# A two-layer graph network on one core: layer 0 gathers rows without a score column, and VectorE makes that column from the gathered rows

## The chip, the core and the metric

One core of a Trainium2 chip. The metric is device time in microseconds of one launch. The kernel before takes 2037.82 us, the median of 3 runs (2037.50 to 2038.42).

## The reference

Two layers of graph attention over 6250 nodes and 106250 edges sorted by target node, 128 features, then a residual and a layer norm. Cut to what matters:

```python
h = x
for l in range(2):
    hh = h @ W[l]
    rh = r_h @ Wr[l]                                  # r_h: one row of 128 for each edge
    hs = hh[src]
    e = hs @ a[:d] + (hh @ a[d:2 * d])[dst] + rh @ a[2 * d:]
    e = where(e > 0, e, 0.01 * e)
    alpha = segment_softmax(e, dst)
    agg = segment_sum(alpha[:, None] * (hs + rh), dst)
    h = relu(agg + hh @ Loop[l])
out = layernorm(x + h)
```

The term `hs @ a[:d]` is a number for each source node: the node's row of `h` times one vector, `W[l] @ a[:d]`. The kernel calls this vector `rider_vec` and the number the row's rider. Below it is called the source score.

## The kernel before, in words

The edges are cut into 64 groups of 1664 edges, 13 tiles of 128. Four of them are "dense": their source rows come from a node table held in SBUF, by matmuls. The other 60 are "gathered", and each layer passes over them in order, in 5 turns of 12 steps. Group n below is the n-th gathered group, 1 to 60 in layer 0 and 61 to 120 in layer 1. In each turn one dense group is scored (late steps) and the one of the turn before is summed (early and middle steps), in pieces laid by a fixed table between the pieces of the gathered groups; the first turn has no summing and the last no scoring.

A gathered group goes through the engines so:

- GpSimd issues 13 indirect DMAs (line 616), each of which brings 128 source rows into `planes`. There is a ring of four buffers: the gathers of group n wait until group n - 4 is summed (`summed_up`) and its indices are there (`idx_loaded`). Group 1 to 4's are issued ahead of everything.
- SP loads indices, edge rows (832 KB), masks and the window of target rows.
- VectorE (`score_group`) makes 13 one-hot tiles (line 1077), 13 fused products of edge rows and target one-hots with two score vectors in PSUM (line 1117, an instruction and the read of its accumulator each), waits for the gather, adds the source scores, which lie in column 128 of each gathered row (line 1132), and runs two scans. TensorE turns the ends of the scans into a row (lines 1656 to 1661), VectorE scans that row (lines 1147, 1149), TensorE brings it back to columns (line 1666), VectorE makes the peaks and lowers the scores (1161 to 1167).
- ScalarE takes exponentials and weighs the one-hot tiles (line 2009), and TensorE adds up the group in 13 matmuls (line 1683) plus one for what carries over (line 1692). While it does, VectorE is at the next group. TensorE's order is written out by hand: the sum of group n comes ahead of the row of group n + 1.

Where the source score of a row comes from depends on the layer. In layer 1 the rows come from `hidden`, where the layer before has stored 129 columns, the last of them the score. In layer 0 there is no such table at the start. So VectorE computes the scores of all 49 blocks of the SBUF node table (`node_riders`, line 1097, in four quarters after groups 1 to 4), SP stores each quarter with its scores to `features` (line 763), and GpSimd gathers from `features` with 129 columns from group 9 on. Groups 1 to 8 gather the bare rows of `x`, and for them VectorE makes the scores from the gathered rows: 13 products of 128 columns with `ps_rider`, a copy of the vector in PSUM, each with an accumulator read into column 128 (line 1128). These are called row products below. The dense groups of layer 0 use the scores in the SBUF table.

Of the kernel before, what the change touches and what calls it, by code (L numbers as in the profile page):

```python
# [26 lines left out]
P = 128  # L27
D = 128
K = 13
RING = 4  # L30
# [23 lines left out]

PLAIN = 2 * RING

# [14 lines left out]
def gnn_program(nc, x, src, dst, dst_flat, src_rows, src_dense, src_tiles, dst_tiles, dst_places, edge_attr,  # L71
# [17 lines left out]

    features = nc.dram_tensor("features", (DUMP, R_PITCH), F32, kind="Internal").ap()  # L90
    hidden = nc.dram_tensor("hidden", (N + P, R_PITCH), F32, kind="Internal").ap()
# [5 lines left out]
    with ExitStack() as ctx:  # L97
# [206 lines left out]
        spare = [psum(f"spare{b}") for b in range(3)]  # L304
        ps_rider = spare[2][:, 3 * P:4 * P]
        ps_low, ps_high, ps_sum_d = spare
# [32 lines left out]
        riders_made = sem("riders_made")  # L339
        features_stored = sem("features_stored")  # L340
        hot_made = sem("hot_made")
# [254 lines left out]
        def _(pool):  # L596
# [29 lines left out]
            def grouped():  # L626
                for l in range(L):
                    if l > 0:
                        pool.wait_ge(stored, 16 * GS * l)
                        pool.wait_ge(stored_d, 16 * GD * l)  # L630

                    def body(turn, kind):
                        for step, slot, r in slots_of(turn):
                            plain = kind == "first" and l == 0 and step < PLAIN
                            if plain and step < RING:
                                continue
                            n = l * GS + RING * r + slot + 1
                            pool.wait_ge(summed_up, n - RING)
                            pool.wait_ge(idx_loaded[slot], 16 * uses(l, r))
                            if kind == "first" and l == 0 and step == PLAIN:  # L640
                                pool.wait_ge(features_stored, 16 * len(QUARTERS))
                            pool.sem_inc(passed, 1)
                            if plain:
                                gather(x, slot, D)
                            else:
                                gather(features if l == 0 else hidden, slot, R_PITCH)

                    turns(pool, body)
# [33 lines left out]
        def _(sp):  # L682
# [39 lines left out]
            def grouped():  # L722
# [36 lines left out]

                def store_features(quarter):  # L760
                    b0, b1 = QUARTERS[quarter]
                    sp.wait_ge(riders_made, b1)
                    sp.dma_start(features[b0 * P:b1 * P, :].rearrange("(b p) d -> p b d", p=P),
                                 table[:, b0:b1, :]).then_inc(features_stored, 16)

                def load_table_again():
# [72 lines left out]
                for l in range(L):  # L839
# [8 lines left out]
                    def body(turn, kind):  # L848
                        ours, built = turn, turn - 1
                        of_ours, of_built = l * GD + turn + 1, l * GD + turn  # L850
                        for step, slot, r in slots_of(turn):
# [20 lines left out]
                            if step == 4 and kind in ("middle", "last"):  # L872
                                store_dense(l, turn - 2, of_built - 1)
                            if kind == "first" and l == 0 and RING <= step < RING + len(QUARTERS):
                                store_features(step - RING)
                            if kind == "first" and l > 0 and step == RING - 1:
# [50 lines left out]
        def _(dve):  # L927
# [144 lines left out]
            def grouped():  # L1072
# [16 lines left out]

                def node_riders(quarter):  # L1090

                    dve.wait_ge(table_loaded, 16 * len(QUARTERS))
                    first, end = QUARTERS[quarter]
                    for blk in range(first, end):
                        if blk >= first + JUNK:
                            dve.wait_ge(riders_made, blk + 1 - JUNK)
                        V.tensor_tensor_reduce(product[:, blk % JUNK, 0, :], table[:, blk, 0:D], ps_rider,
                                               1.0, 0.0, ALU.mult, ALU.add,
                                               table[:, blk, D:R_PITCH]).then_inc(riders_made, 1)
                    dve.wait_ge(riders_made, end)  # L1100
# [278 lines left out]
                for l in range(L):  # L1379
                    edge_vectors(l)  # L1380
                    if l == 0:
                        rider_vector()
                    score_group(l, 0, 0, nothing, nothing, nothing, nothing, l == 0)
                    if l == 0:
                        node_riders(0)
                    V.tensor_copy(held_peak[0:1, GD - 1:GD], peak[0:1, 0, 0:1]).then_inc(held_peak_made, 1)

                    def body(turn, kind):
# [3 lines left out]
                        for step, slot, r in slots_of(turn):  # L1392
# [36 lines left out]
                            if has_after:  # L1429
                                after, after_round = step_on(slot, r, 1)  # L1430
                                score_group(l, after_round, after, after_part, nothing, before_row, after_carried,
                                            l == 0 and first and step < PLAIN - 1)
                                if l == 0 and first and step + 1 < len(QUARTERS):
                                    node_riders(step + 1)
                            else:
                                after_part()
                                if late:
                                    residual_sum(l, before[1], before[0])
# [813 lines left out]
```

## Time and profile before

| | |
|---|---|
| median of 3 runs | 2037.82 us |
| profiled execution: time, span | 2034.11 us, 2032.3 us |
| busy in the span: GpSimd, VectorE, TensorE, ScalarE | 1503.7, 1473.3, 1718.8, 845.5 us |
| GpSimd's idle between gathers | 477.5 us in 1551 pieces |
| granted TensorE clock, mean | 0.893 |
| layer 0: first and last source-score addition | 49.7 us, 1000.2 us |
| layer 1: first gather | 1023.2 us |
| traffic | 254.3 MB, 125 GB/s |

In the page "POOL" is GpSimd, "DVE" VectorE, "PE" TensorE, "ACT" ScalarE. A gather on GpSimd stands there as a busy piece of about 0.94 us, the time in which it makes the descriptors, with a pause of 0.30 us ahead of it that has no releaser ("issue"); the two repeat. Such a pause is part of GpSimd's work on the gathers and not a wait for anyone. The transfers run on their own after that.

A row of VectorE's products names the custom instruction (`CUSTOM_DVE_ANT_0`) and the accumulator read (`DVE_READ_ACCUMULATOR2_ANT`) apart. Their durations overlap those of the next instruction, so the cost of one product is the distance between two starts, not the sum of durations.

### The profile page before, as it was taken

The page shows a single profiled execution, that of the slowest core. Times are in us where ns is not written, and L with a number is a line of the kernel's source. Part 1 is how long each engine was busy: PE and PEld are TensorE (multiplying, and loading weights), DVE is VectorE, ACT ScalarE, POOL GpSimd, SP SyncE. Part 2 cuts the span into 40 slices and gives each one's busy share as a digit, 9 for nine tenths or more (in the row PEclk, how much of TensorE's full clock was granted, in tenths as well). Part 3 has the DMA queues.
Part 4 walks back from the last instruction along what each step waited for, and adds up shares of the span by engine and source line. Part 5 has one row for each costly group of instructions (what it writes and reads, how often), then busy time and mean ns, then how long its engine had stood idle before and what let it go on. Part 6 is the DMA issues. An engine that isn't in the chain of part 4 may idle for free.

```text
span 2032.3 us, 37647 instructions
## 1 busy us (share of the span) xinstructions
PE 1718.8 (85%) x8563; PEld 1333.4 (66%) x8563; DVE 1473.3 (72%) x7929; ACT 845.5 (42%) x2861; POOL 1503.7 (74%) x1582
## 2 busy tenths in 40 slices
PE   2778999888987998999848887998898889898987
PEld 1556677666766776767636665777677667777776
DVE  7888778757776767775446786778677778777765
ACT  0333545344443434453313334544454445344534
POOL 7777677777777777777467777777777777777774
PEclk9878899989997998899867877989899879988998
DMA  7565455454445444444364535454545455544441
GB/s 203 138 146 144 111 148 129 106 139 117 123 110 134 130 122 112 122 112 112 94 172 117 132 101 150 118 130 111 152 124 128 105 139 135 134 116 118 115 117 40
DMA packets 352097, 254.26 MB, mean 125 GB/s; under 512 B 51839, under 2 KB 325753, under 8 KB 351865
## 3 DMA queue, kind: packets, MB, share of 16 engines
q1 hardware_dynamic: 301945, 148.64, 27.6%
q0 software_dynamic: 49920, 103.08, 21.0%
q8 instruction: 77, 1.26, 0.3%
q14 instruction: 155, 1.27, 0.2%
HBM read 239.78 MB, written 11.80 MB: 124 GB/s over the span
## 4 chain that ended last, share of the span: by engine, by line
POOL 48%; issue 17%; PE 15%; DVE 5%; DMA 2%; SPq 1%; ACT 1%; DVEq 0%; POOLq 0%; ACTq 0%
POOL planes L616 48%; PE ps_sum L1683 7%; PE spare L1779 2%; DMA planes<-hidden,src_idx 1%; DVE product L1117 1%; PE ps_chain L1666 1%; DVE planes L1077 1%; DVE product L1256 1%; PE ps_chain L1659 0%; PE ps_sum L1692 0%; PE ps_chain L1661 0%; PE spare L1706 0%; PE spare L1754 0%; DMA src_idx<-src 0%; PE spare L1767 0%
## 5 line engine op out<-in xcount | busy, mean ns | idle before, releaser
L1683 PE MATMUL ps_sum<-planes 128*128 128x260 f32 x3120 | 890.0, 429 | 62.7 <-ACT planes L2009 48.5
L616 POOL DMA_INDIRECT planes<-hidden,src_idx x780 | 748.4, 959 | 262.0 <-issue 235.9
L616 POOL DMA_INDIRECT planes<-features,src_idx x676 | 650.3, 962 | 211.0 <-issue 210.7
L1683 PEld LDWEIGHTS ps_sum<-planes 128*128 128x128 f32 x3120 | 627.0, 213 | 187.3 <-ACT planes L2009 79.5
L1117 DVE CUSTOM_DVE_ANT_0 product<-planes,ps_vec 128x256 f32<-128x256 f32 x1560 | 550.4, 416 | 16.0 <-PE ps_vec L1632 8.5
L2009 ACT ACTIVATE planes<-planes,alpha 128x128 f32<-128x128 f32 x1560 | 505.3, 393 | 3.9
L1077 DVE TENSOR_SCALAR planes<-column,rel 128x128 f32<-128x128 f32 x1560 | 322.8, 297 | 3.3 <-issue 2.0
L2016 ACT ACTIVATE alpha<-lowered 128x13 f32<-128x13 f32 x120 | 25.7, 214 | 472.2 <-DVE lowered L1167 472.2
L1132 DVE TENSOR_TENSOR score_raw<-score_part,planes 128x13 f32<-128x13 f32 x120 | 22.7, 190 | 191.9 <-DMA planes<-hidden,src_idx 120.1
L1659 PE MATMUL ps_chain<-shift_down,run_fwd 128*1 128x128 f32 x240 | 47.3, 280 | 126.5 <-DVE run_bwd L1142 126.3
L1147 DVE TENSOR_TENSOR_SCAN carried<-mask_row,ps_chain 1x128 f32<-1x128 bf16 x120 | 48.8, 407 | 128.8 <-PE ps_chain L1661 127.7
L1117 DVE DVE_READ_ACCUMULATOR2_ANT score_part<- 128x1 f32 x1560 | 128.2, 82 | 0.0
L1666 PEld LDWEIGHTS ps_chain<-ones,carried 1*128 1x128 f32 x480 | 69.5, 205 | 88.8 <-DVE carried L1149 79.2
L616 POOL DMA_INDIRECT planes<-x,src_idx x104 | 100.5, 967 | 31.6 <-issue 31.0
L1779 PE MATMUL spare<-cells,table 128*128 128x156 f32 x784 | 123.2, 308 | 0.0
L1666 PE MATMUL ps_chain<-ones,carried 1*128 1x1 f32 x480 | 79.7, 266 | 50.1 <-DVE carried L1149 49.8
L1779 PEld LDWEIGHTS spare<-cells,table 128*128 128x128 f32 x784 | 111.5, 198 | 5.8 <-issue 5.8
L1999 ACT ACTIVATE log_var<-mean_var,eps 128x1 f32<-128x1 f32 x60 | 17.7, 294 | 231.6 <-DVE mean_var L1195 227.6
L1659 PEld LDWEIGHTS ps_chain<-shift_down,run_fwd 128*1 128x1 f32 x240 | 10.3, 81 | 139.0 <-DVE run_bwd L1142 135.0
L1161 DVE SCALAR_TENSOR_TENSOR peak_b<-head_pen,ps_chain,peak_a 128x13 f32<-128x13 bf16 (+1 forms) x120 | 28.6, 239 | 90.4 <-PE ps_chain L1666 87.3
L2051 ACT ACTIVATE cells<-spare 128x300 f32<-128x300 f32 x104 | 43.0, 413 | 120.9 <-PE spare L1754 114.2
L1976 ACT ACTIVATE mean_rows<-ps_sum,inv_total 128x256 f32<-128x256 f32 x120 | 55.8, 465 | 81.8 <-DVE inv_total L1181 81.7
(305 smaller groups left out, 2417.2 us busy)
## 6 DMA issues: line engine op xcount, KB each, us to landing
planes<-edge_attr SPq DMA_DIRECT2D x120, 832.0 KB
planes<-hidden,src_idx POOLq DMA_INDIRECT x780
planes<-features,src_idx POOLq DMA_INDIRECT x676
src_row<-row_table SPq DMA_DIRECT2D x8, 832.0 KB
hot_edges<-edge_attr SPq DMA_DIRECT2D x8, 832.0 KB
hidden<-result SPq DMA_DIRECT2D x60, 64.5 KB
window<-x SPq DMA_DIRECT2D x60, 64.0 KB
window<-hidden SPq DMA_DIRECT2D x60, 64.0 KB
```

The lines of the kernel that those rows point to most:

```text
L616: nc.gpsimd.indirect_dma_start(planes[:, X_OF[slot], t, 0:width], None, what[0:N, :], bass.IndirectOffsetOnAxis(ap=src_idx[:, slot, t:t + ...
L1077: ins = V.tensor_scalar(planes[:, HOT_OF[slot], t, 0:D], column[:], of_group(rel, g, t), None, ALU.is_equal)
L1117: V.tensor_tensor_reduce(product[:, t % JUNK, :, :], scored_of(slot, t), ps_edge_dst, 1.0, 0.0, ALU.mult, ALU.add, score_part[:, b, t:t + ...
L1147: V.tensor_tensor_scan(carried[0:1, 0:P], mask_row[0:1, slot, P:2 * P], ps_row, -BIG, ALU.add, ALU.max)
L1161: V.scalar_tensor_tensor(peak_b[:, b, :], head, ps_cols[:, 0:1], peak_a[:, b, :], ALU.add, ALU.max).then_inc(peak_b_made, 1)
L1659: T.matmul(ps_row, run_fwd[:, b, K - 1:K], shift_down[:], start=False, stop=True)
L1666: ins = T.matmul(ps_cols[:, c:c + 1], carried[0:1, c * P:(c + 1) * P], ones[0:1, 0:1], start=True, stop=True)
L1683: ins = T.matmul(ps_sum[b][:, 0:S_COLS], planes[:, HOT_OF[slot], t, 0:D], added_of(slot, t), start=t == 0, stop=alone and t == K - 1)
L1779: ins = T.matmul(ps_low[:, 0:COLS], table[:, blk, 0:D], cells_of(blk), start=blk == 0, stop=blk == BLOCKS - 1)
L1976: A.activation(mean_rows[:].rearrange("p (h d) -> p h d", h=2), ps_sum[b][:, 0:S_COLS].rearrange("p (h w) -> p h w", h=2)[:, :, 0:D], ACT. ...
L2009: A.activation(planes[:, HOT_OF[slot], t, 0:D], planes[:, HOT_OF[slot], t, 0:D], ACT.Copy, scale=alpha[:, b, t:t + 1]).then_inc(weighted_m ...
L2051: A.activation(cells_of_tile(c, 0, LOW), ps_low[:, 0:LOW_KEYS].rearrange("p (b s) -> p b s", s=SPAN), ACT.Copy).then_inc(low_taken, 1)
```

## The change

In layer 0 every group now gathers the 128 columns of `x`, and VectorE makes the row products in every group of layer 0: 52 groups more than before (9 to 60), 13 products each. The table `features`, its four stores on SP and GpSimd's one wait for them go. The scores of the SBUF table are still made, since the dense groups use them. The vector's copy in PSUM moves from the last quarter of the bank of `spare2` to that of `ps_vec`, because the dense groups' sums use `spare2` later; `node_riders` gets a wait, so that VectorE doesn't read that bank while TensorE writes target scores into it. Layer 1 is as it was.

```diff
-    features = nc.dram_tensor("features", (DUMP, R_PITCH), F32, kind="Internal").ap()
...
-        ps_rider = spare[2][:, 3 * P:4 * P]
+        ps_rider = ps_vec[:, 3 * P:4 * P]
...
                         for step, slot, r in slots_of(turn):
-                            plain = kind == "first" and l == 0 and step < PLAIN
-                            if plain and step < RING:
+                            if kind == "first" and l == 0 and step < RING:
                                 continue
                             n = l * GS + RING * r + slot + 1
                             pool.wait_ge(summed_up, n - RING)
                             pool.wait_ge(idx_loaded[slot], 16 * uses(l, r))
-                            if kind == "first" and l == 0 and step == PLAIN:
-                                pool.wait_ge(features_stored, 16 * len(QUARTERS))
                             pool.sem_inc(passed, 1)
-                            if plain:
+                            if l == 0:
                                 gather(x, slot, D)
                             else:
-                                gather(features if l == 0 else hidden, slot, R_PITCH)
+                                gather(hidden, slot, R_PITCH)
...
-                            if kind == "first" and l == 0 and RING <= step < RING + len(QUARTERS):
-                                store_features(step - RING)
...
-                def node_riders(quarter):
-
+                def node_riders(quarter, scored):
+
+                    dve.wait_ge(dst_scored, scored)
                     dve.wait_ge(table_loaded, 16 * len(QUARTERS))
...
                 for l in range(L):
-                    edge_vectors(l)
                     if l == 0:
                         rider_vector()
+                    edge_vectors(l)
                     score_group(l, 0, 0, nothing, nothing, nothing, nothing, l == 0)
                     if l == 0:
-                        node_riders(0)
+                        node_riders(0, 2)
...
                                 score_group(l, after_round, after, after_part, nothing, before_row, after_carried,
-                                            l == 0 and first and step < PLAIN - 1)
+                                            l == 0)
                                 if l == 0 and first and step + 1 < len(QUARTERS):
-                                    node_riders(step + 1)
+                                    node_riders(step + 1, n + 2)
```

VectorE's queue at group 9, the first whose scores change hands. Before, the last fused product of edges is followed by the addition of the source scores (line 1132):

```order
L1117 ISA product,score_part<-planes,ps_vec 128x256
L1117 ISA score_part 128x1
L1132 TENSOR_TENSOR score_raw<-score_part,planes 128x13
L1135 SCALAR_TENSOR_TENSOR score<-score_raw 128x13
L1141 SCALAR_TENSOR_TENSOR run_fwd<-step_pen,score 128x13
L1142 SCALAR_TENSOR_TENSOR run_bwd<-back_pen,score 128x13
```

Now 13 pairs of a row product (line 1115, the first of them waits for the gather) and its accumulator read stand between; this is the last pair:

```order
L1115 ISA product,planes<-planes,ps_vec 128x128
L1115 ISA planes 128x1
L1119 TENSOR_TENSOR score_raw<-score_part,planes 128x13
L1122 SCALAR_TENSOR_TENSOR score<-score_raw 128x13
L1128 SCALAR_TENSOR_TENSOR run_fwd<-step_pen,score 128x13
L1129 SCALAR_TENSOR_TENSOR run_bwd<-back_pen,score 128x13
```

So 26 instructions have been put ahead of the addition, and with it ahead of the two scans for which TensorE waits; nothing else in the group has moved on VectorE.

GpSimd's queue where the grouped path begins. Before, after groups 5 to 8 (52 gathers of `x`) come those of `features`, 129 columns wide:

```order
L517 UNCONDITIONAL_BRANCH
L616 DMA planes<-x,src_idx 128x128 x52
L616 DMA planes<-features,src_idx 128x129 x208
L534 UNCONDITIONAL_BRANCH
L534 ISA
```

Now all of these are of `x`, 128 columns wide:

```order
L514 UNCONDITIONAL_BRANCH
L613 DMA planes<-x,src_idx 128x128 x260
L531 UNCONDITIONAL_BRANCH
L531 ISA
L635 ISA
```

The number of gathers and their order are the same; only the table and the width have changed.

## Rows read from the trace of the kernel before

**Rows 1.** The page, part 4: the chain that ended last, shares by engine.

```profile
POOL 48%; issue 17%; PE 15%; DVE 5%; DMA 2%; SPq 1%; ACT 1%; DVEq 0%; POOLq 0%; ACTq 0%
```

**Rows 2.** The page, part 5: gathers of layer 0 (busy us, mean ns).

```profile
L616 POOL DMA_INDIRECT planes<-features,src_idx x676 | 650.3, 962 | 211.0 <-issue 210.7
...
L616 POOL DMA_INDIRECT planes<-x,src_idx x104 | 100.5, 967 | 31.6 <-issue 31.0
```

**Rows 3.** Timeline, GpSimd: first gathers of groups 5, 9, 60, 61 (start, us).

```profile
72.54 0.95 POOL L616 DMA_INDIRECT planes<-x,src_idx  x1 [0.30 <-issue]
...
137.70 0.94 POOL L616 DMA_INDIRECT planes<-features,src_idx  x1 [0.30 <-issue]
...
982.67 0.95 POOL L616 DMA_INDIRECT planes<-features,src_idx  x1 [0.30 <-issue]
...
1023.17 0.94 POOL L616 DMA_INDIRECT planes<-hidden,src_idx  x1 [24.57 <-DMA hidden<-result]
```

**Rows 4.** Waits of GpSimd, whole span: total us, times, longest us.

```profile
POOL planes L616 <- issue: 477.5, 1551, 5.2
...
POOL planes L616 <- PE ps_sum L1692: 1.8, 6, 0.3
```

**Rows 5.** Waits of VectorE, 169 to 1003 us (groups 9 to 60).

```profile
DVE carried L1147 <- PE ps_chain L1661: 80.8, 51, 5.7
DVE score_raw L1132 <- DMA planes<-features,src_idx: 68.3, 27, 4.3
...
DVE aimed L1315 <- PE spare L1757: 8.4, 12, 1.7
```

**Rows 6.** Timeline, VectorE, end of group 7's scores, with row products.

```profile
146.98 0.08 DVE L1117 DVE_READ_ACCUMULATOR2_ANT score_part<- 128x1 f32 x1
147.21 0.29 DVE L1128 CUSTOM_DVE_ANT_0 product<-planes,spare 128x128 f32<-128x128 f32 x1
...
147.42 0.28 DVE L1128 CUSTOM_DVE_ANT_0 product<-planes,spare 128x128 f32<-128x128 f32 x1
...
150.04 0.18 DVE L1132 TENSOR_TENSOR score_raw<-score_part,planes 128x13 f32<-128x13 f32 x1
```

**Rows 7.** Timeline, VectorE, groups 12 and 13, without row products.

```profile
225.77 0.18 DVE L1132 TENSOR_TENSOR score_raw<-score_part,planes 128x13 f32<-128x13 f32 x1
...
229.58 0.41 DVE L1147 TENSOR_TENSOR_SCAN carried<-mask_row,ps_chain 1x128 f32<-1x128 bf16 x1 [3.12 <-PE ps_chain L1661]
...
239.35 0.08 DVE L1117 DVE_READ_ACCUMULATOR2_ANT score_part<- 128x1 f32 x1
239.53 0.18 DVE L1132 TENSOR_TENSOR score_raw<-score_part,planes 128x13 f32<-128x13 f32 x1
...
245.40 0.24 DVE L1161 SCALAR_TENSOR_TENSOR peak_b<-head_pen,ps_chain,peak_a 128x13 f32<-128x13 bf16 x1 [0.71 <-PE ps_chain L1666]
```

**Rows 8.** Timeline, VectorE, groups 5 and 6, with row products.

```profile
120.51 0.18 DVE L1132 TENSOR_TENSOR score_raw<-score_part,planes 128x13 f32<-128x13 f32 x1
...
135.36 0.18 DVE L1132 TENSOR_TENSOR score_raw<-score_part,planes 128x13 f32<-128x13 f32 x1
...
136.98 0.41 DVE L1147 TENSOR_TENSOR_SCAN carried<-mask_row,ps_chain 1x128 f32<-1x128 bf16 x1 [0.92 <-PE ps_chain L1661]
```

**Rows 9.** Windows: stretch, us, busy of each engine, PEclk, DMA share, GB/s.

```profile
120.50:166.90 46.40, 38.80 (x180) 29.75 (x180) 39.90 (x249) 17.52 (x61) 35.13 (x37) 0.85 0.63 154
166.90:1000.20 833.30, 743.89 (x3800) 578.73 (x3801) 601.32 (x3249) 364.75 (x1234) 628.05 (x653) 0.91 0.48 122
```

**Rows 10.** Timeline, VectorE, group 1 and the first table product.

```profile
51.78 0.41 DVE L1147 TENSOR_TENSOR_SCAN carried<-mask_row,ps_chain 1x128 f32<-1x128 bf16 x1 [1.38 <-PE ps_chain L1661]
...
53.70 0.24 DVE L1161 SCALAR_TENSOR_TENSOR peak_b<-head_pen,ps_chain,peak_a 128x13 f32<-128x13 bf16 x1 [1.13 <-PE ps_chain L1666]
...
54.33 0.28 DVE L1097 CUSTOM_DVE_ANT_0 product<-table,spare 128x128 f32<-128x128 f32 x1
```

**Rows 11.** Timeline, TensorE, group 2's target scores into ps_vec.

```profile
54.71 0.77 PE L1632 MATMUL ps_vec<-window_t,dst_wide 128*128 128x128 f32 x2
```

More of the change, by code:

```diff
@@ L52 @@
 SLOTS = 12
-PLAIN = 2 * RING
 def split(groups):
@@ L339, in gnn_program @@
         riders_made = sem("riders_made")
-        features_stored = sem("features_stored")
         hot_made = sem("hot_made")
@@ L758, in load_own_rows @@
                     sp.dma_start(residual[:, slot, :], x[bass.ds(at, P), :]).then_inc(residual_loaded[slot], 16)
[L760 to L764, printed above, removed]
                 def load_table_again():
```

## The prediction

> **What bounds the kernel now.** The first view to read is the chain that ended last, by engine: GpSimd has 48% of it and "issue" 17%, against 15% for TensorE and 5% for VectorE [rows 1]. The reader is to see that the "issue" pieces lie between GpSimd's gathers, not in a wait for anyone. The two groups of gathers say the same: about 0.96 us busy and 0.31 us of pause for each, with `x` (967 ns) as with `features` (962 ns) [rows 2]. Then GpSimd's own waits: apart from "issue", a wait for the sum of an old group comes to 1.8 us in all [rows 4]. So the ring of four buffers is nearly always free in time, and GpSimd sets the pace. That pace is (137.70 - 72.54) / 4 = 16.29 us a group where `x` is gathered and (982.67 - 137.70) / 51 = 16.57 us where `features` is [rows 3].
>
> Next, how much room VectorE has, as the change gives it all the work. From 166.9 us, where group 8's source scores are added, to 1000.2 us, where group 60's are, it is busy for 601 of 833.3 us, TensorE for 744 [rows 9]. What counts is not the idle share but what ends the idle time. VectorE waits 68.3 us for gathers to land, in 27 of the 52 groups 9 to 60 [rows 5]: real slack. It waits 80.8 us, 51 times, for the row that TensorE makes of the scan ends [rows 5]. Of each such wait 0.92 us is the round trip itself, since it stands there also when VectorE comes last [rows 8]; the rest, 80.8 - 51 x 0.92 = 33.9 us, is TensorE being late with the sum of the group before, and later work on VectorE can hide in it. Together 102 us, or 1.97 us a group.
>
> **The row products, the main term.** In group 7, which has them, the last read of the edge products starts at 146.98 and the addition at 150.04, 3.06 us later; in group 13, which has not, the distance is 239.53 - 239.35 = 0.18 us [rows 6, 7]. So the block costs 2.88 us, of which 13 x 0.21 us are the products (147.42 - 147.21). It stands behind the wait for the gather and ahead of the scans, so all of it lies on VectorE's chain, and TensorE's row, VectorE's peaks, ScalarE's exponentials and the group's sum queue behind it. 52 groups: 149.8 us. GpSimd needs 16.3 to 16.6 us a group, and VectorE now needs (833.3 - 68.3 - 33.9 + 149.8) / 52 = 16.94 us. The bound passes from GpSimd to VectorE: 149.8 - 68.3 - 33.9 = +47.6 us.
>
> A check on a single group: from group 12 to 13 takes 239.53 - 225.77 = 13.76 us with a row wait of 3.12; take 2.20 of it out, add 2.88, and 14.44 us are forecast. Groups 5 to 6, with row products, took 135.36 - 120.51 = 14.85 [rows 7, 8]. The method is not too dear, if anything 0.4 us too cheap, which for 52 groups would be 21 us more.
>
> Bounds of this term. Below: the waits for cells from TensorE, 8.4 us [rows 5], could go too. That leaves 149.8 - 68.3 - 33.9 - 8.4 = 39 us. Above: TensorE's lateness stays where it is (in steps that sum a dense group it is busy nearly without a break), and only the gather waits are eaten: 81.5 us. I take 47.6, since in groups 5 and 6 the row wait had fallen to the 0.92 us of the round trip [rows 8].
>
> **TensorE's clock.** While VectorE has row products, the granted clock is 0.85 of full (120.5 to 166.9 us), afterwards 0.91 [rows 9]. With the two levels 1.2 and 2.4 GHz that is 30% against 18% of the time at the lower one. In group 1 two round trips that VectorE waits out took 1.38 and 1.13 us, with the clock at full 0.92 and 0.71 [rows 7, 8, 10], so 0.88 us more a group at the low level. 12% of 52 groups by 0.88 us: +5.5 us. Nothing if the clock doesn't fall, 23 us if 26 groups more run at the low level (26 x 0.88). The Trainium skill, "TensorE: Matmul & The Clock Gate", part 1, says that the throttled state is the default and activity releases it; the clock in the stretch with row products agrees in direction.
>
> **The new wait in `node_riders`.** Only the first of the four is late: its first product starts at 54.33, while TensorE's write of group 2's target scores runs from 54.71 to 55.48 [rows 10, 11], so 1.15 us. Queued behind it on VectorE are all of group 2's one-hots and products. The other three come after a whole group and find their write done, since TensorE makes it ahead of the peaks. +1.1 us.
>
> **What goes.** The wait for `features` cost nothing: group 9's first gather follows with the usual 0.30 us [rows 3]. The four stores of 0.8 MB went beside a GpSimd-bound stretch: 0. What they cover on the DMA side is edge loads that are three groups ahead. The gathers themselves cost GpSimd the same [rows 2]; at VectorE's pace their 0.3 us a group of difference doesn't count. The other bank for the vector: at that point TensorE doesn't write `ps_vec`, and the price of a product with its operand in PSUM is already in the 2.88 us. Layer 1 is unchanged, and it can't start until the last group is stored; no part of layer 0's delay is given back there.
>
> The Trainium skill, "VectorE: DVE Perf Modes", the section on the TRN2 errata, gives an instruction with a source in PSUM 120 cycles and one for each column at 0.96 GHz. For 128 columns that is an estimate of 258 ns where the trace has 210 from start to start; by it the sum would be 52 x 13 x 0.048 = 32 us larger. The measured distance is used.
>
> **The sum.** 47.6 + 5.5 + 1.1 = 54.2 us. The profiled execution took 2034.1 us and so comes to 2088.3; the runs lie 3.7 us above it, which gives 2092 us for the median. What can be told from no change here is about 0.2%, 4 us.
>
> **Rivals.**
> - *The block is covered.* If the waits that go come to more than 2.88 us a group, GpSimd stays the bound: 2038. For it: GpSimd is saturated, and VectorE has 28% idle. Against it: what can be freed is 1.97 us a group. Chance 0.05.
> - *Faster.* Gathers of `x` are made at 16.29 us a group, those of `features` at 16.57. If the table is the reason, GpSimd gains 52 x 0.28 = 14.6 us, and the time is 2023. It decides only if VectorE's block adds under 1.97 us. Against it: the mean of one gather is no shorter with `x` [rows 2], and the pace of the first groups is that of a VectorE that does fewer other things. Chance 0.04.
> - *TensorE's lateness stays and the clock falls.* 81.5 + 11 (twice the 5.5) + 1.1 = +94: 2131. For it: the steps that sum a dense group leave TensorE no gaps. Against it: row waits at the bare round trip in groups 5 and 6. Chance 0.13.
> - *More cover*, at the lower bound, 39 us and no loss by the clock: 2077. Chance 0.15.
> - *The errata's price.* 54 + 32: 2124. No reason is seen why a later row product should cost more than an early one. Chance 0.03.
> - The forecast, 2092, has 0.60, with a range of its own from 2079 to 2107.
>
> The range of 8 in 10 reaches from 2066 to 2125. Faster: 0.04. Within 0.2%: 0.05. Slower: 0.91.
>
> **What would show it.** In the profile after: row products 780 times at 0.21 us from start to start; no wait of the source scores for a gather in groups 9 to 60 but a few; waits of GpSimd for a group's sum (now 1.8 us) of some 30 to 50 us in layer 0; row waits near 0.92 us; VectorE first in the chain up to the layer's end; group 60's scores at about 1054 us and 1000 us from there to the end, as now. Wrong if GpSimd still has no waits in layer 0, if gather waits stay, or if row waits stay at 80 us. If the clock's mean in layer 0 stays at 0.91, that term goes.

## The result and the profile after

The changed kernel takes 2096.93 us (median of 4 runs, 2091.54 to 2101.25) beside 2038.12 us for the one before (4 runs, 2037.50 to 2041.44). The ratio is 1.0285, with a 95% interval of 1.0271 to 1.0298: slower by 2.9%. The forecast was 2092 us. The profiled execution took 2091.54 us (span 2089.7), where the prediction's sum gave 2088.3 for it. It is the fastest of the four runs, 5.4 us below their median.

The chain that ended last (page, part 4; shares of the span) is to be read against [rows 1]:

```profile
POOL 28%; DVE 19%; PE 16%; issue 14%; DMA 1%; DVEq 1%; SPq 1%; ACT 0%; POOLq 0%; ACTq 0%
```

GpSimd's share, with "issue", falls from 65% to 42%, VectorE's rises from 5% to 19%. The part of the chain that lies in groups 9 to 60 says it plainer (166.9 to 1000.2 us before, then 168.8 to 1052.0 us after; shares of that stretch by line, the costliest of them, and the view breaks the second row off; the chain is followed back to 205 us before and 411 us after):

```profile
by line: POOL planes L616 57.7%; issue 19.5%; PE ps_sum L1683 4.4%; PE spare L1779 1.6%; DVE product L1117 1.2%; DVE planes L1077 0.9%; DMA planes<-features,src_idx 0.6%; PE ps_chain L1666 0.6%; DMA src_idx<-src 0.5%; DVE product L1256 0.5%
...
by line: issue 9.8%; DVE product L1115 9.7%; DVE product L1104 9.6%; DVE planes L1063 7.7%; PE ps_sum L1670 4.7%; PE ps_chain L1653 2.3%; DVE score_part L1104 2.3%; PE spare L1766 1.8%; PE ps_chain L1646 1.5%; PE spare L1741 1.4%; PE ps_cha
```

Before, the gathers (`POOL planes`) hold 58% of the stretch and the pauses 20%. After, no gather is in this part of the chain; the row products (line 1115), the edge products (line 1104) and the one-hots (line 1063) lead it beside the pauses without a releaser. Where the two layers part shows in VectorE's timeline (start us, us, operation): the addition of the source scores of groups 8 and 60.

```profile
168.78 0.25 DVE L1119 TENSOR_TENSOR score_raw<-score_part,planes 128x13 f32<-128x13 f32 x1
...
1052.00 0.18 DVE L1119 TENSOR_TENSOR score_raw<-score_part,planes 128x13 f32<-128x13 f32 x1
```

Groups 9 to 60 take 883.2 us, before 833.3 [rows 9]: +49.9. What comes ahead of them is 1.9 us longer, and what follows, 2089.7 - 1052.0 = 1037.7 against 2032.3 - 1000.2 = 1032.1, is 5.6 us longer. Together 57.4, the whole difference of the two spans.

The 49.9 us don't come evenly. By the additions of the source scores, the 16 groups from 9 to 24 take 31.3 us more than before (272.9 for 241.6), the 12 from 25 to 36 3.8 more (205.8 for 202.0), the 13 from 37 to 49 17.4 more (227.4 for 210.0), and the last 11 2.7 less (177.1 for 179.8). What a mean over the layer says of slack holds for the sum and not for a turn.

VectorE's waits over groups 9 to 60, 171 to 1055 us (total us, times, longest us), against [rows 5]:

```profile
DVE carried L1134 <- PE ps_chain L1648: 40.2, 49, 1.9
DVE peak_b L1148 <- PE ps_chain L1653: 39.2, 37, 2.6
DVE aimed L1302 <- PE spare L1744: 8.9, 12, 1.5
```

There is no row for a gather any more, where there were 68.3 us in 27 groups. The row wait has gone from 80.8 to 40.2 us, in the mean of its 49 times 0.82 us, below the 0.92 us of a bare round trip. The waits for cells have stayed. So two kinds of slack were eaten and one was not. The windows of this stretch say the same (columns as in [rows 9]):

```profile
168.80:1052.00 883.20, 763.80 (x3806) 590.71 (x3806) 746.69 (x4601) 365.80 (x1234) 629.50 (x654) 0.89 0.43 115
```

VectorE is busy 145 us more, the row products of 52 groups; TensorE's clock is 0.89 where it was 0.91. A group as it now looks, group 24:

```profile
441.53 0.08 DVE L1115 DVE_READ_ACCUMULATOR2_ANT planes<- 128x1 f32 x1
441.64 0.18 DVE L1119 TENSOR_TENSOR score_raw<-score_part,planes 128x13 f32<-128x13 f32 x1
...
443.26 0.41 DVE L1134 TENSOR_TENSOR_SCAN carried<-mask_row,ps_chain 1x128 f32<-1x128 bf16 x1 [0.92 <-PE ps_chain L1648]
...
444.74 0.24 DVE L1148 SCALAR_TENSOR_TENSOR peak_b<-head_pen,ps_chain,peak_a 128x13 f32<-128x13 bf16 x1 [0.70 <-PE ps_chain L1653]
```

In this group nothing is waited for but TensorE's two round trips, 0.92 and 0.70 us. Over the 52 groups the first comes 49 times and the second 37 times.

GpSimd has fallen idle, but not where a reader would look for it. Its wait for a group's sum is 3.4 us in all. It stands still in three places of layer 0 and at the change of layers (timeline, GpSimd):

```profile
236.57 0.95 POOL L613 DMA_INDIRECT planes<-x,src_idx  x1 [14.27 <-issue]
...
642.85 0.94 POOL L613 DMA_INDIRECT planes<-x,src_idx  x1 [8.24 <-issue]
...
854.80 0.94 POOL L613 DMA_INDIRECT planes<-x,src_idx  x1 [14.99 <-issue]
...
1075.02 0.94 POOL L613 DMA_INDIRECT planes<-hidden,src_idx  x1 [39.78 <-DMA hidden<-result]
```

These are groups 14, 38, 50 and 61. The first three are the second group of a turn. SP's queue (timeline, SP; the last line below is the load of group 14's indices) shows what holds group 14:

```profile
204.80 0.82 SPq L735 DMA_DIRECT2D mask_row<-row_masks  x1
230.48 0.35 SPq L787 DMA_DIRECT2D alpha_table<-alpha_d  x1
...
233.59 0.34 SPq L679 DMA_DIRECT2D src_idx<-src  x1
```

After group 13's loads SP stands for 25 us before the store of the dense group's weights, and the indices of group 14 are queued behind that. In the kernel with doubled products (e4, below) the trace names the index load as what ended the pause ahead of group 14, and in the kernel before the pause is there too, short: it is the 5.2 us that [rows 4] gives as the longest "issue" (GpSimd, e4 and then before):

```profile
245.95 0.94 POOL L613 DMA_INDIRECT planes<-x,src_idx  x1 [20.25 <-DMA src_idx<-src]
...
224.59 0.94 POOL L616 DMA_INDIRECT planes<-features,src_idx  x1 [5.23 <-issue]
```

In the changed kernel the pause costs nothing: GpSimd is three groups ahead, and VectorE waits for no gather in groups 9 to 60. At the change of layers GpSimd waits 39.8 us where it waited 24.6 [rows 3]: it was done early and VectorE wasn't.

### The profile page after: what moved, and what is told of

Same layout as the page of the kernel before. It is cut to its first block, busy times and chain, and to the rows that moved or that the text cites. A ratio compares the mean times of both kernels' runs of the same rounds, so it can differ in the third digit from the quotient of the medians.

```text
span 2089.7 us, 38998 instructions
## 1 busy us (share of the span) xinstructions
PE 1742.7 (83%) x8563; PEld 1348.5 (65%) x8563; DVE 1619.1 (77%) x9281; ACT 846.8 (41%) x2861; POOL 1507.9 (72%) x1582
## 4 chain that ended last, share of the span: by engine, by line
POOL 28%; DVE 19%; PE 16%; issue 14%; DMA 1%; DVEq 1%; SPq 1%; ACT 0%; POOLq 0%; ACTq 0%
POOL planes L613 28%; PE ps_sum L1670 5%; DVE product L1104 4%; DVE product L1115 4%; DVE planes L1063 3%; PE spare L1766 2%; PE ps_chain L1653 1%; DVE score_part L1104 1%; PE ps_chain L1646 1%; DVE product L1243 1%; PE ps_chain L1648 1%; PE spare L1741 1%; DMA planes<-hidden,src_idx 1%; PE spare L1744 1%; DVE peak_b L1148 0%
## 5 line engine op out<-in xcount | busy, mean ns | idle before, releaser
L613 POOL DMA_INDIRECT planes<-x,src_idx x780 | 750.5, 962 | 279.4 <-issue 273.2
L1115 DVE CUSTOM_DVE_ANT_0 product<-planes,ps_vec 128x128 f32<-128x128 f32 x780 | 167.3, 281 | 6.5
L1653 PEld LDWEIGHTS ps_chain<-ones,carried 1*128 1x128 f32 x480 | 74.9, 220 | 91.6 <-DVE carried L1136 81.0
L1653 PE MATMUL ps_chain<-ones,carried 1*128 1x1 f32 x480 | 85.0, 277 | 50.0 <-DVE carried L1136 49.8
```

Source lines behind the costliest of these rows:

```text
L613: nc.gpsimd.indirect_dma_start(planes[:, X_OF[slot], t, 0:width], None, what[0:N, :], bass.IndirectOffsetOnAxis(ap=src_idx[:, slot, t:t + ...
L1115: V.tensor_tensor_reduce(product[:, t % JUNK, 0, :], planes[:, X_OF[slot], t, 0:D], ps_rider, 1.0, 0.0, ALU.mult, ALU.add, planes[:, X_OF[ ...
L1653: ins = T.matmul(ps_cols[:, c:c + 1], carried[0:1, c * P:(c + 1) * P], ones[0:1, 0:1], start=True, stop=True)
```

## Experiments

Each kernel was run beside the kernel before on the same chip; its median there drifted between 2041 and 2045 us, so ratios are compared, and a difference of two ratios is turned into us with 2041. The changed kernel stands at 1.0285.

### The row products alone, the table alone

e1 takes the changed kernel and leaves the products out from group 9 on:

```diff
-                                            l == 0)
+                                            l == 0 and first and step < 2 * RING - 1)
```

> The changed kernel (gathers of x in all of layer 0, no table stored) with the row products of groups 9 to 60 left out: their source scores are whatever column 128 holds. Theory (the 52 blocks of row products on VectorE are the whole loss): GpSimd is the bound again, 2038 us, within 6. Rival (the gathers of x, or the code around them, are slower than those of features): near 2097. Rival (x is gathered faster, 16.29 instead of 16.57 us a group): 2023. VectorE's waits for gathers return to about 68 us in layer 0.

It took 2043.62 us, ratio 1.0008 (0.9995 to 1.0020). VectorE waits for gathers again in layer 0:

```profile
DVE score_raw L1119 <- DMA planes<-x,src_idx: 79.2, 35, 4.9
```

From group 9's first gather to group 60's, GpSimd takes 16.67 us a group here, with `x`, where it took 16.57 with `features`.

e2 is the other half: the kernel before, with its table and its stores, and the products in every group (`own_riders` is `l == 0`, the vector in `ps_vec`).

> The kernel before, which stores features with scores and gathers 129 columns from it, but with the row products in every group of layer 0 as well (they write the same numbers again); the vector's copy lies in ps_vec as in the changed kernel. Theory (row products alone): the time of the changed kernel, 2097 us, within 6. Rival (a part of the loss comes from the table or the width of the gathers): between 2038 and 2090.

It took 2098.07 us, ratio 1.0290 (1.0264 to 1.0316), the changed kernel's. So the whole loss is the products, and storing or not storing the table, and 512 or 516 bytes a row, is worth nothing that can be measured. The rival of faster gathers of `x` fell with e1. The copy's move to the bank of `ps_vec` and its new wait weren't tried apart, but e1 has both and loses nothing that can be measured, and a product takes 0.21 us from start to start with the copy in either bank ([rows 6] and the changed kernel).

### How much is hidden

e3 makes 7 of the 13 products in groups 9 to 60, e4 makes 26:

```diff
-                        for t in range(K):
+                        many = K if isinstance(n, int) and n <= 2 * RING else 7        # e4: 26
...
+                        for t in range(many):
```

> The changed kernel with 7 instead of 13 row products in each of groups 9 to 60 (the scores of six tiles are left out, what column 128 holds is used). A block of 7 x 0.21 + 0.17 = 1.63 us is less than the mean slack of 1.97 us before. Theory with slack that is pooled over groups by the ring of buffers: 2038 to 2042. Theory with slack group by group (what a group can't hide is lost): 20 us at most, 2052 to 2058. Rival (no cover by TensorE's lateness, only gather waits hide): 52 x 1.63 - 68 = 17, 2055. Rival (proportional, 59 x 7 / 13): 2070.

> The changed kernel with 26 row products in each of groups 9 to 60, each made twice. Theory (VectorE is the bound in layer 0 and all slack is used up): 52 x 13 x 0.21 = 141 us more than the changed kernel, 2238 us, and GpSimd idle by as much. Rival (other waits still give, so that the price of a product is about 59 / 676 us as from before to after): 2156. Rival (TensorE, left idle, falls to the lower clock and is the bound in turn): over 2260.

e3 took 2046.40 us, ratio 1.0030 (1.0019 to 1.0042): 6 us for products that take 85 us on VectorE. That is near the theory of pooled slack (2038 to 2042) and under the sum group by group (20 us), which speaks for the first: the ring of four buffers lets VectorE run late in one group and make it up in another, so slack is a sum over many groups as long as the lead lasts. The six products more of the changed kernel take 6 x 0.21 x 52 = 65 us and cost 1.0285 - 1.0030 = 0.0255, 52 us.

e4 took 2275.53 us, ratio 1.1143 (1.1122 to 1.1163), 175 us over the changed kernel by the ratios (178.6 by the medians of two chips), where 13 x 0.21 x 52 = 142 were expected. Its windows (columns as in [rows 9]) from group 8 to 60, and the waits in it:

```profile
168.87:1235.40 1066.53, 837.39 (x3806) 646.34 (x3806) 888.96 (x5954) 367.21 (x1234) 631.37 (x654) 0.81 0.35 95
```

```profile
DVE peak_b L1150 <- PE ps_chain L1655: 61.2, 40, 3.2
DVE carried L1136 <- PE ps_chain L1650: 46.7, 47, 1.4
DVE aimed L1304 <- PE spare L1746: 14.7, 12, 1.7
```

VectorE's busy time is up by the 142 us. The rest are its waits for TensorE, which should have got shorter and got longer: the column wait from 39.2 to 61.2, the row wait from 40.2 to 46.7, the cells from 8.9 to 14.7. The granted clock is 0.81. The time is the third rival's and not the theory's, though TensorE is busy for only 837 of 1067 us and isn't the bound itself. So the clock was tried by itself.

### TensorE's clock

e6 puts 4 filler matmuls in each group of the changed kernel, e8 puts 14 in each of groups 9 to 60 of e4:

```diff
                         pe.wait_ge(drop_made, n - 1)
+                        if l == 0:
+                            for _ in range(4):                # e8: 14, from group 9 on
+                                T.matmul(ps_chain[:, 3 * P:4 * P], identity[:], identity[:], start=True, stop=True)
```

> The changed kernel with 4 filler matmuls of 128 x 128 on TensorE in each group of layer 0, put before the row of the scans, where TensorE waits 72 us for VectorE; they write to an unused corner. Their time is 0.9 us a group at the full clock. Theory (VectorE's chain is the bound and the clock term is small): within 5 us of 2097, with the granted clock in layer 0 up from 0.89 if activity raises it, and then up to 6 us less. Rival (clock is a large part of the loss): over 15 us less at a clock of 0.95 or more. Rival (TensorE is as much the bound as VectorE): up to 40 us more.

e6 took 2099.59 us, ratio 1.0282 (1.0266 to 1.0298): no change. The clock of groups 9 to 60 rose to 0.91. The column wait got shorter and the row wait, ahead of which the fillers stand, longer (row and then column wait of groups 9 to 60; 39.3 and 39.2 us in the changed kernel in the same stretch):

```profile
DVE carried L1134 <- PE ps_chain L1651: 53.5, 50, 3.4
DVE peak_b L1148 <- PE ps_chain L1656: 34.5, 36, 1.4
```

> The kernel with each row product made twice (2276 us, 37 us more than 13 x 0.21 us a group explain, at a granted clock of 0.81 in layer 0) with 14 filler matmuls of 128 x 128 on TensorE in each of groups 9 to 60, ahead of the row of the scans, where TensorE is idle for some 4 us. Theory (the 37 us are TensorE's clock: the round trips and the late steps at 1.2 GHz): the clock goes over 0.9 and the time falls to 2240 to 2250. Rival (the 37 us have nothing to do with the clock): 2270 to 2280, with the clock up. Rival (the fillers are too long for the gap and delay the row): over 2285.

e8 took 2248.75 us, ratio 1.1022 (1.0996 to 1.1049). With more work on TensorE the kernel is 25 us faster by the ratios (27 by the medians), and the time is in the range that the clock theory gave. The clock isn't: it was to go over 0.9 and came to 0.89.

```profile
169.71:1208.08 1038.37, 936.05 (x5262) 772.12 (x5262) 888.68 (x5953) 366.12 (x1234) 631.37 (x654) 0.89 0.38 98
```

```profile
DVE carried L1136 <- PE ps_chain L1653: 48.2, 47, 2.6
DVE peak_b L1150 <- PE ps_chain L1658: 39.3, 37, 2.5
DVE aimed L1304 <- PE spare L1749: 9.3, 12, 1.7
```

The clock is back at 0.89, the level of the changed kernel, VectorE's busy time is the same, the column wait is back at 39.3 us and the wait for cells at 9.3. The row wait, which has the fillers ahead of it, is 1.5 us longer. So in e4 some 25 of the 33 us that the products don't explain were TensorE's clock in what VectorE waits for. In the changed kernel, with 0.89 against 0.91, the like is small: e6 got nothing for it.

### Fewer, or better placed, instructions on VectorE

e5 fuses the row product with the edge product. The three planes of a slot happen to be equally spaced, and the three vectors lie side by side in `ps_vec`:

```diff
+                    if own_riders:
+                        dve.wait_ge(gathered[slot], 16 * K * uses(l, turn))
...
+                            V.tensor_tensor_reduce(product[:, t % JUNK, :, :], fused_of(slot, t), ps_edge_dst_rider,
+                                                   1.0, 0.0, ALU.mult, ALU.add,
+                                                   score_raw[:, b, t:t + 1]).then_inc(part_made, 1)
```

> The changed kernel, but in layer 0 the row product is fused with the edge product: one product of 384 columns (edge rows, target one-hots, gathered rows against three vectors that lie side by side in ps_vec) instead of one of 256 and one of 128, its sum written as the raw score at once, so that the addition of the source scores goes as well. The wait for the gather moves ahead of the 13 products. Nothing is left out. A 256-column product takes 0.34 us from start to start and a 128-column one 0.21, so 384 columns about 0.48: 13 x 0.48 = 6.2 us against 7.7 for both blocks and the addition. Theory (VectorE's own time in layer 0 is the bound): 1.4 us a group or 71 us less than 2097, until GpSimd bounds again: 2036 to 2052. Rival (the earlier wait for the gather costs what is saved, as the products can't run ahead of it): 2070 to 2090.

It took 2048.80 us, ratio 1.0031 (1.0019 to 1.0042), in the range of the first theory: by the ratios it is 52 us faster with instructions that do the same arithmetic. VectorE is busy 682.6 us in groups 9 to 60 instead of 746.7. Not all of the 52 us are loss won back: groups 1 to 8 make row products in the kernel before too, and get faster as well. In the two profiles group 8's scores come 11.4 us earlier, and groups 9 to 60 take 853.8 us, 29 less than in the changed kernel and 20 more than before.

e7 keeps all products but makes 7 of each group's one group earlier, in the two round trips:

```diff
                             def before_row():
...
+                                gap_products(range(0, IN_ROW))
...
                             def after_carried():
...
+                                gap_products(range(IN_ROW, IN_GAPS))
```

> The changed kernel with 7 of the 13 row products of each group (from group 3 on) made one group earlier, in the two places where VectorE waits for TensorE's round trips: 4 after the scans, ahead of the wait for the row (0.92 us), and 3 after the carried scans, ahead of the wait for the columns (0.7 us). These 7 read the vector from SBUF, as TensorE writes to the bank of its copy meanwhile. Nothing is left out and no product is saved. Theory (VectorE's chain is the bound, its busy time together with the round trips that it waits out): 37 of the 48 row waits and 35 of the column waits are plain round trips, so 37 x 0.84 + 35 x 0.63 = 53 us are hidden: 2044 us, or 2040 if GpSimd bounds first. Rival (VectorE's busy time alone is the bound, or products with both inputs in SBUF are dearer): 2080 to 2100. Rival (the gathers aren't there one group earlier): over 2097.

It took 2066.89 us, ratio 1.0123 (1.0098 to 1.0147): 33 us gained by the ratios, of the 53 expected. The waits say where the rest went:

```profile
DVE row_product L1098 <- DMA planes<-x,src_idx: 37.6, 17, 5.6
DVE carried L1144 <- PE ps_chain L1665: 19.9, 20, 2.8
DVE peak_b L1158 <- PE ps_chain L1670: 9.5, 14, 1.2
```

In groups 9 to 60 row and column waits fell by 49 us together, and 37.6 us of waits for gathers came back, because a group is now wanted one group earlier. In the two profiles this stretch gained 15.6 us, and what comes ahead of it 8.7. The theory and the third rival were both at work. e9 tells them apart: the same places are filled with 7 of the group's 13 one-hots instead, which are as long but need no gather.

> The changed kernel with 7 of the 13 one-hot tiles of each group of layer 0 (from group 3 on) made one group earlier, in the same two places where e7 made 7 row products: 4 ahead of the wait for the row, 3 ahead of the wait for the columns. A one-hot takes 0.21 us from start to start like a row product, but needs no gather; its buffer is free once the group two before is summed. Nothing is left out. Theory (round trips are time that VectorE's chain can use; in e7 the gather waits of 38 us took most of it back): 2040 to 2052 us. Rival (e7 gained only 30 us because waits for TensorE shift to another place): 2065 to 2075.

It took 2048.77 us, ratio 1.0014 (1.0005 to 1.0024), as the theory said. VectorE is busy 748.7 us in groups 9 to 60, the same within 2 us as in the changed kernel, and yet by the ratios 55 of the 58 us are gone. In the profiles groups 9 to 60 take 40 us less than in the changed kernel, and still 10 more than before; group 8's scores come 7 us earlier, where the kernel before has row products as well:

```profile
161.67:1004.76 843.09, 745.14 (x3806) 577.68 (x3806) 748.66 (x4601) 363.44 (x1234) 632.46 (x657) 0.92 0.47 120
```

```profile
DVE product L1119 <- DMA planes<-x,src_idx: 14.0, 10, 2.4
DVE peak_b L1152 <- PE ps_chain L1665: 11.6, 15, 1.9
...
DVE carried L1138 <- PE ps_chain L1660: 5.0, 20, 0.3
```

So the bound was VectorE's chain, that is its work and the round trips that it waits out, and not its work alone.

e10 puts both together, the fused products and the one-hots in the gaps:

> The kernel with the fused products of 384 columns (2049 us) with 7 one-hots of each group of layer 0 in the gaps as well. Nothing is left out. Theory (below VectorE's bound GpSimd's gathers set the time, as before the change): 2036 to 2044, no more than before. Rival (gathers of x go at a faster pace once VectorE keeps up): 2023 to 2030. Rival (what is left over before is TensorE, not GpSimd): 2049 as without the gaps.

It took 2048.35 us, ratio 1.0013 (1.0003 to 1.0024), no better than e9. By the ratio that is 0.13% over the kernel before, 2041 us on its first chip, inside the theory's range. The third rival's 2049 us are e5's, whose ratio is 1.0031, so e10 lies a little below it too, though the intervals touch; the two times are alike because the kernel before takes 2045.43 us on this chip and 2042.60 on e5's. In layer 0 GpSimd runs without a break: its longest pause without a named releaser is 0.3 us, and VectorE waits 61.2 us for gathers in groups 9 to 60, and 38.6 us for TensorE's sums ahead of the one-hots. Group 60's first gather even starts earlier than before (978.40 us, and 982.67 in [rows 3]):

```profile
978.40 0.94 POOL L619 DMA_INDIRECT planes<-x,src_idx  x1 [0.30 <-issue]
```

Yet group 60's scores come 26.7 us after it, at 1005.1 us, where they came 17.8 us after it before. Behind the last gather now stand 13 fused products, 6.3 of these 8.9 us, which before had their like ahead of the wait. So GpSimd's pace isn't what ends layer 0 later than before; what else comes into the last 2.6 us wasn't taken apart. The faster gathers of `x` are not there here either.

e11 puts 7 one-hots in the gaps of the kernel before, in both layers:

> The kernel before the change, with 7 one-hots of each group made in the same gaps, in both layers. Nothing is left out. Theory (the kernel before is bound by GpSimd's gathers, so a shorter chain on VectorE gives nothing but the few groups in which GpSimd waits): 2032 to 2042, the kernel before within 0.3%. Rival (VectorE's chain is part of the bound before the change too, in the steps with dense work): 10 to 25 us less.

It took 2036.88 us, ratio 0.9959 (0.9946 to 0.9972): 0.4% faster than the kernel before, and the lowest ratio of all. That is 8.6 us by the medians of the same chip, between what the theory and the rival gave by ratio. Its waits (VectorE, groups 9 to 60):

```profile
DVE score_raw L1136 <- DMA planes<-features,src_idx: 106.9, 35, 6.4
DVE planes L1079 <- PE ps_sum L1704: 51.8, 31, 3.8
...
DVE carried L1151 <- PE ps_chain L1673: 7.2, 27, 0.3
```

The row waits fall from 80.8 to 7.2 us, but that is moved and not won: the gather waits rise from 68.3 to 106.9, and 51.8 us of waits for TensorE's sums ahead of the one-hots are new. In the profile group 8's scores come 8.2 us earlier than before, groups 9 to 60 take 5.4 us more, and group 60's scores come 2.7 us earlier (997.7 for 1000.4). So the start gets faster, and groups 9 to 60 take most of that back. The rest of the 8.6 us can't be placed: the profiled execution (span 2034.6 us) is no shorter than that of the kernel before (2032.3), which is the fastest on record of its kernel.

## Why the prediction came out as it did

- **GpSimd is the bound before, and VectorE after.** Right. e1 and e2 part the change cleanly, and the chain has changed hands in layer 0. What the prediction read past is that GpSimd isn't the bound in all of groups 9 to 60 before: group 9's scores come 43.5 us after its first gather and group 60's 17.8 us, so over the first ten or so VectorE still catches up, and by group 24 there are 31.3 of the 49.9 us. The sum is one of VectorE's time over the whole stretch and so holds all the same.
- **The block's price, 2.88 us a group.** Right in size: VectorE is busy 145 us more in 52 groups, against 149.8 with the latency at the block's end. Groups 9 to 60 take 16.98 us each where 16.94 was worked out, before the clock.
- **What hides: 68.3 us of gather waits and 33.9 us of TensorE's lateness.** The gather waits went to nothing, as said. The row wait fell by 40.6 us, 6.7 more than the term held, because in some groups it went under the 0.92 us taken as its floor. Against that other waits for TensorE grew (the columns from 36.3 to 39.2, the dense group's row from 2.5 to 5.7 us). Net for groups 9 to 60, with the clock: +49.9 where 53.1 were forecast.
- **The clock term, 5.5 us.** This step missed: it took the clock of the first groups (0.85) for all of layer 0, and that was 0.89. By its own formula 0.02 of clock, 4% of the time at the lower level, is 1.8 us. The mechanism is there, as e4 and e8 show, but the stretch that was read for the size was the start, where TensorE has no dense group to sum: it is busy 84% of 120.5 to 166.9 us [rows 9], and 86% of groups 9 to 60 in the changed kernel. It should have been read as a lower bound of the clock. What 0.02 of clock costs wasn't measured by itself; the column wait is 39.2 us at 0.89 and 34.5 at 0.91 (e6). And the 0.02 is loose: over whole executions of about 2040 us the kernel before shows from 0.869 to 0.893, and the 0.893 is its profile.
- **The new wait, 1.1 us.** Right; VectorE's timeline before the first table product is below. What comes ahead of group 9's scores grew by 1.9 us in all, and where the other 0.8 come from isn't known.

```profile
55.60 0.29 DVE L1084 CUSTOM_DVE_ANT_0 product<-table,ps_vec 128x128 f32<-128x128 f32 x1 [1.10 <-PE ps_vec L1619]
```

- **Layer 1 unchanged.** The number missed by 5.6 us. From group 60's scores to the end the profiled executions took 1032 us before and 1038 after. That the products cause it isn't shown: over the eleven experiments it is 1034 to 1041 us, 1035 in e1 without products and 1037 in e11. The one profile of before stands at the lower end of that. What makes layer 1 differ from one execution to the next wasn't found.
- **GpSimd's 30 to 50 us of waits.** The amount was right (14.3 + 8.2 + 15.0 us, and 15.2 more at the change of layers), since GpSimd's work is the same in a longer layer, but the wait was not: this step missed. It was forecast as a wait for a group's sum, which is 3.4 us, and is a wait for indices that are queued on SP behind the dense group's weights. Its sign was on view before, in the 5.2 us ahead of group 14.
- **The errata's price** of a product with an operand in PSUM, which the Trainium skill's page "VectorE: DVE Perf Modes", the section on the TRN2 errata, puts at 120 cycles and one a column, an estimate of 258 ns, isn't borne out as a distance between starts: it is 0.21 us wherever products stand in a row, and 0.21 in e7 with both operands in SBUF (the recorded duration of one is 0.28 to 0.29). VectorE's timeline in e7:

```profile
509.72 0.29 DVE L1098 CUSTOM_DVE_ANT_0 row_product<-planes,rider_vec 128x128 f32<-128x128 f32 x1
...
509.93 0.29 DVE L1098 CUSTOM_DVE_ANT_0 row_product<-planes,rider_vec 128x128 f32<-128x128 f32 x1
```

- **The rivals.** Full cover and a faster pace of `x` were refuted by the result and e1, the uncovered block by the row wait that fell to half. That the time came out within 5 us of 2092 is in part luck, as the misses have both signs: -3.2 us in groups 9 to 60, +0.8 ahead of them, +5.6 behind them, and +1.7 as the median lies 5.4 us above the profiled execution and not 3.7.

## What to carry to other kernels

When work is added to an engine that isn't the bound, its idle time is not its slack. Take the waits one by one by what ends them: waits for data that comes early once the engine is late are slack, and so is the part of a wait that is over the bare round trip; the round trip itself is not, until something independent is put in it (e9: the same busy time, 55 us less by the ratios). Work for such a place must not need what the pipeline delivers last (e7 against e9).

## What the hardware showed beyond the forecast

- Leaving TensorE idle costs its clock, and the engine that waits for its round trips pays: with the row products doubled in e4, TensorE is busy 79% of groups 9 to 60 instead of 86%, the granted clock fell to 0.81, and 14 filler matmuls a group, no use for the result, made that kernel some 25 us faster, at 0.89 (e8).
- The start-to-start distance of a fused multiply and reduce on VectorE goes with the columns and a fixed part: 0.21 us at 128, 0.34 at 256 and 0.475 at 384 columns, on one line that would have some 75 ns at no columns, an estimate. Fusing 128 and 256 into 384, and with it the addition of the source scores, saved 64 us of busy time in 52 groups (e5). VectorE's timeline there:

```profile
459.49 0.55 DVE L1113 CUSTOM_DVE_ANT_0 product<-planes,ps_vec 128x384 f32<-128x384 f32 x1
...
459.96 0.55 DVE L1113 CUSTOM_DVE_ANT_0 product<-planes,ps_vec 128x384 f32<-128x384 f32 x1
```

- Gathering 512 instead of 516 bytes a row made no difference to GpSimd (962 ns a gather in both cases) or to the time.
